# Another spread of the side work over the attention blocks, and two sets of output buffers

### Which function is being tuned?

```python
th = conv1x1(feature_map, w_theta).reshape(B, L, HW)      # L = 64
ph = conv1x1(feature_map, w_phi).reshape(B, L, HW)
g = conv1x1(feature_map, w_g).reshape(B, L, HW)
lat = casual_attention(th, ph, g).reshape(B, L, H, W)     # softmax over 4096 keys
sa_out = gamma_sa * conv1x1(lat, w_o) + feature_map
enc = conv1x1(sa_out, w_theta).reshape(B, L, HW)
phi_c = broadcast(concepts.T)                             # 256 concepts
lat2 = casual_attention(enc, phi_c, phi_c).reshape(B, L, H, W)
out = gamma_moca * conv1x1(lat2, w_o) + sa_out
```

### Which lines change?

Concept blocks are done 1, 2, 2, 1, 1, 1 beside attention blocks 0 to 5, and output blocks 3 and 5 beside blocks 6 and 7. Outputs alternate between two sets of buffers: `resid` with `side_split`, and slot 0 of `x_in` with `cqueries`. The high and low halves of the latents, kept in HBM side by side, are loaded into the 128 partitions by one DMA and no longer by two. The table for blocks with two concept steps is the one of before; the others are new.

```diff
+CONCEPTS_BESIDE = (1, 2, 2, 1, 1, 1, 0, 0)
+OUTPUTS_BESIDE = (0, 0, 0, 0, 0, 0, 3, 5)
+OUTPUTS_START = 6
+SIDE = ("one", "two", "two", "one", "one", "one", "three", "five")
...
+        out_mix = [side_split, cqueries]
+        out_x = [x_in[:, 0, :, :], resid]
...
             def load_parts(view, b, j, to, loaded):
-                for h in range(2):
-                    src = view[h, ds(b, 1), :, block_cols(j)].rearrange("a l n -> (a l) n")
-                    sp.dma_start(raw(to[64 * h:64 * h + 64, :]), src).then_inc(loaded, 16)
+                sp.dma_start(raw(to[:, :]), view[b, :, block_cols(j)]).then_inc(loaded, 16)
...
+            def load_out_x(b, m):
+                sp.wait_ge(out_stored[m % 2], 16 * users(b, m) + FIRST)
+                sp.dma_start(out_x[m % 2][:, :, :], x_view[b, :, :, block_cols(m)]).then_inc(out_x_loaded[m % 2], 16)
...
+                    for m in range(OUTPUT_FROM[j], OUTPUT_FROM[j + 1]):
+                        sp.wait_ge(resid_added, outputs_done(KTILES * ((b - 1) * BLOCKS + m + 1)))
+                        if m + 2 < BLOCKS:
+                            load_parts(mix_load, b - 1, m + 2, out_mix[m % 2], mix_loaded[m % 2])
+                        sp.dma_start(out_view[b - 1, :, :, block_cols(m)], out_x[m % 2][:, :, :])\
+                          .then_inc(out_stored[m % 2], 16)
+                        if m + 2 < BLOCKS:
+                            load_out_x(b - 1, m + 2)
...
+DVE_SIDE = {
+    "one": {
+        6: ("latents",), 10: ("0 enc",), 12: ("0 max 0",), 13: ("0 max 1",), 24: ("0 normalize",)},
...
+    "three": {
+        6: ("latents",), 9: ("0 output 0",), 10: ("0 output 1",), 12: ("0 output 2",), 14: ("0 output 3",),
+        16: ("1 output 0",), 18: ("1 output 1",), 20: ("1 output 2",), 22: ("1 output 3",), 24: ("2 output 0",),
+        26: ("2 output 1",), 28: ("2 output 2",), 31: ("2 output 3",)},
+    "five": {
+        6: ("latents",), 8: ("0 output 0",), 9: ("0 output 1",), 11: ("0 output 2",), 12: ("0 output 3",),
+        13: ("1 output 0",), 14: ("1 output 1",), 15: ("1 output 2",), 17: ("1 output 3",), 18: ("2 output 0",),
+        19: ("2 output 1",), 20: ("2 output 2",), 21: ("2 output 3",), 23: ("3 output 0",), 24: ("3 output 1",),
+        25: ("3 output 2",), 26: ("3 output 3",), 27: ("4 output 0",), 29: ("4 output 1",), 30: ("4 output 2",),
+        31: ("4 output 3",)}}
```

More of the change, by code:

```diff
@@ L1 @@
+import itertools
 import math
@@ L21 @@
 PAIRS = BLOCKS // 2
-HALF = BLOCKS // 2
+CONCEPTS_BESIDE = (1, 2, 2, 1, 1, 1, 0, 0)
+OUTPUTS_BESIDE = (0, 0, 0, 0, 0, 0, 3, 5)
+CONCEPT_FROM = list(itertools.accumulate(CONCEPTS_BESIDE, initial=0))
+OUTPUT_FROM = list(itertools.accumulate(OUTPUTS_BESIDE, initial=0))
+OUTPUTS_START = 6
+SIDE = ("one", "two", "two", "one", "one", "one", "three", "five")
 LEAD = 3
@@ L55, in __init__ @@
         self.parts = parts
-        self.lat_loaded, self.mix_loaded = sem("lat_loaded" + name), sem("mix_loaded" + name)
-        self.resid_loaded = sem("resid_loaded" + name)
-        self.mix_stored, self.out_stored = sem("mix_stored" + name), sem("out_stored" + name)
+        self.lat_loaded = sem("lat_loaded" + name)
+        self.mix_stored = sem("mix_stored" + name)
 def attention_kernel(nc, x, w_thetaphi, w_g, w_o_t, w_o, concepts_t, concepts, gamma_sa, gamma_moca, consts, out):
@@ L70, in attention_kernel @@
     out_view = out.rearrange("b (k p) n -> b p k n", p=PART)
[L74 to L79, removed]
+    lat_dram = nc.dram_tensor("lat_scratch", (BATCH, 2, PIXELS * LATENT), fp32).ap()
+    mix_dram = nc.dram_tensor("mix_scratch", (BATCH, 2, PIXELS * LATENT), fp32).ap()
+    lat_store = lat_dram.rearrange("b h (j s p c) -> b j p h s c", j=BLOCKS, s=SUBS, p=PART)
+    mix_store = mix_dram.rearrange("b h (j s p c) -> b j p h s c", j=BLOCKS, s=SUBS, p=PART)
+    lat_load = lat_dram.rearrange("b h (l n) -> b (h l) n", l=LATENT)
+    mix_load = mix_dram.rearrange("b h (l n) -> b (h l) n", l=LATENT)
     ctx = ExitStack()
@@ L210, in attention_kernel, with users @@
         raw = lambda ap: ap.bitcast(fp32)
+        out_mix = [side_split, cqueries]
+        out_x = [x_in[:, 0, :, :], resid]
+        mix_loaded = [sem(f"mix_loaded{i}") for i in range(2)]
+        out_x_loaded = [sem(f"out_x_loaded{i}") for i in range(2)]
+        out_stored = [sem(f"out_stored{i}") for i in range(2)]
+        def users(b, m):
+            return b * (BLOCKS // 2) + m // 2
         tail_banks = [side_bank, max_bank]
@@ L314, in load_parts @@
             def load_parts(view, b, j, to, loaded):
-                for h in range(2):
-                    src = view[h, ds(b, 1), :, block_cols(j)].rearrange("a l n -> (a l) n")
-                    sp.dma_start(raw(to[64 * h:64 * h + 64, :]), src).then_inc(loaded, 16)
+                sp.dma_start(raw(to[:, :]), view[b, :, block_cols(j)]).then_inc(loaded, 16)
             def store_parts(view, b, j, parts, stored):
                 for h in range(2):
[L321 to L326, removed]
+                    sp.dma_start(view[b, j, :, h, :, :], raw(parts[:, h, :, :])).then_inc(stored, 16)
             def store_lat(b, j):
@@ L348, in attend @@
                     load_next(b, j)
[L349 to L353, removed]
-                        store_lat(b, j - 1)
[L355 to L360, removed]
-                        sp.wait_ge(lanes[0].mix_stored, 32 * BLOCKS * b + FIRST)
[L362 to L376, removed]
@@ new lines, in attend @@
+                if j > 0 and not (side and j < OUTPUTS_START):
+                    store_lat(b, j - 1)
+                for m in range(CONCEPT_FROM[j], CONCEPT_FROM[j + 1] if side else CONCEPT_FROM[j]):
+                    sp.wait_ge(enc_ready, (b - 1) * BLOCKS + m + 1)
+                    if m < BLOCKS - 1:
+                        load_parts(lat_load, b - 1, m + 1, side_split, lanes[0].lat_loaded)
+                    if m == CONCEPT_FROM[j] and j > 0:
+                        store_lat(b, j - 1)
@@ new lines, in attend @@
+                if side:
+                    for m in range(CONCEPT_FROM[j], CONCEPT_FROM[j + 1]):
+                        store_mix(b - 1, m)
+                    if j == OUTPUTS_START - 1:
+                        if not is_last(b):
+                            sp.wait_ge(x_low_pool, (b + 1) * BLOCKS + 1)
+                            sp.wait_ge(x_low_dve, (b + 1) * BLOCKS + 1)
+                        load_out_x(b - 1, 0)
+                        load_out_x(b - 1, 1)
+                        sp.wait_ge(lanes[0].mix_stored, 32 * BLOCKS * b + FIRST)
+                        load_parts(mix_load, b - 1, 0, out_mix[0], mix_loaded[0])
+                        load_parts(mix_load, b - 1, 1, out_mix[1], mix_loaded[1])
+                    for m in range(OUTPUT_FROM[j], OUTPUT_FROM[j + 1]):
[6 more added lines that the diff above has]
+                            load_out_x(b - 1, m + 2)
@@ L382, in batch @@
                 if not is_last(b):
+                    sp.wait_ge(out_stored[0], 16 * users(b, 0) + FIRST)
                     load_x_ahead(b + 1, 0)
@@ L411, in _ @@
             tail_lat(0)
-            sp.wait_ge(lanes[0].out_stored, 16 * (BATCH - 1) * BLOCKS + FIRST)
+            for stored in out_stored:
+                sp.wait_ge(stored, 16 * users(BATCH - 1, 0) + FIRST)
             sp.wait_ge(probs_used, BATCH * BLOCKS * KEYTILES)
@@ L480, in attend @@
                     split_probs(b, j, t)
-                    for step in (POOL_CONCEPTS if j < HALF else POOL_OUTPUTS).get(t, ()):
+                    for step in POOL_SIDE[SIDE[j]].get(t, ()):
                         if step == "latents":
@@ L485, in attend @@
                         elif side:
-                            m = 2 * j + int(step[0])
+                            m = CONCEPT_FROM[j] + int(step[0])
                             mix_low_step((b - 1) * BLOCKS + m, m)
@@ L546, in lat_high_step @@
                 if b > 0:
-                    act.wait_ge(lanes[0].mix_stored, 32 * ((b - 1) * BLOCKS + min(BLOCKS, 2 * (j + 1))) + FIRST)
+                    act.wait_ge(lanes[0].mix_stored, 32 * ((b - 1) * BLOCKS + CONCEPT_FROM[j + 1]) + FIRST)
                 nc.scalar.activation(parts[:, 0, :, :], kept(j), ACT.Copy).then_inc(lat_high, 1)
@@ L596, in attend @@
                     exp_scores(b, j, t)
-                    for step in (ACT_CONCEPTS if j < HALF else ACT_OUTPUTS).get(t, ()):
+                    for step in ACT_SIDE[SIDE[j]].get(t, ()):
                         if step == "sums":
@@ L659, in _ @@
             out_gain = float(1.0 / math.sqrt(LATENT))
-            released = (lat_ready, lat_stored, clat_ready, lanes[0].mix_stored, lanes[0].out_stored, lat_low, mix_low,
+            released = (lat_ready, lat_stored, clat_ready, lanes[0].mix_stored, out_stored[0], lat_low, mix_low,
                         resid_added, sums_copied, sums_turned, low_ready, values_ready)
-            released += (lanes[1].mix_stored, lanes[1].out_stored)
```

(147 more changed lines are left out.)

### What does the profiler show before the change?

One profiled execution on the slowest core, in us unless ns is written; L12 is line 12 of the kernel. 1 busy time (PEld: TensorE's weight loads), 2 busy tenths in 40 slices (PEclk: granted clock), 3 DMA queues, 4 the chain that ended last, 5 costly groups with the idle time before them and its releaser, 6 DMA issues.

```text
span 3613.3 us, 52790 instructions
## 1 busy us (share of the span) xinstructions
PE 3422.9 (95%) x15816; PEld 2646.8 (73%) x15816; DVE 3131.0 (87%) x5296; ACT 2773.3 (77%) x5121; POOL 2856.2 (79%) x2244
## 2 busy tenths in 40 slices
PE   6999999999899999999899999999999999999985
PEld 5777678777687776877678776787777876787754
DVE  7999689997899968999789987999779997899953
ACT  5888778887788877888678886888778887688861
POOL 2999858997689967899588994889948898589960
PEclk9999999999999999999999999999999999999986
DMA  4000121134212341123401234113331134211346
GB/s 133 7 10 8 36 84 27 45 121 140 62 26 62 113 151 37 33 71 122 144 20 33 82 126 130 27 26 105 121 108 30 42 113 126 59 28 43 122 133 209
DMA packets 263949, 281.30 MB, mean 78 GB/s; under 512 B 144112, under 2 KB 144624, under 8 KB 263664
## 3 DMA queue, kind: packets, MB, share of 16 engines
q1 hardware_dynamic: 263664, 277.92, 25.5%
HBM read 168.82 MB, written 100.66 MB: 75 GB/s over the span
## 4 chain that ended last, share of the span: by engine, by line
PE 67%; POOL 8%; DVE 7%; issue 7%; DMA 5%; ACT 3%; SPq 1%; POOLq 0%; DVEq 0%; ACTq 0%
PE sum_bank L1109 10%; PE score_bank L948 10%; PE score_bank L952 9%; PE sum_bank L1104 9%; PE max_bank L882 9%; POOL probs_low L465 7%; PE score_bank L914 3%; DVE total_bank L764 3%; PE side_bank L1011 3%; PE side_bank L914 2%; DVE tile_max L712 2%; DMA resid<-in_x 1%; DMA out<-resid 1%; PE side_bank L963 1%; PE side_bank L965 1%
## 5 line engine op out<-in xcount | busy, mean ns | idle before, releaser
L465 POOL TENSOR_TENSOR probs_low<-probs,probs_high 128x512 fp32r<-128x512 f32 x2048 | 2617.7, 1305 | 323.7 <-PE sum_bank L1109 228.9
L564 ACT ACTIVATE probs<-score_bank 128x512 f32<-128x512 f32 x2048 | 1232.3, 602 | 461.9 <-PE score_bank L952 361.7
L712 DVE TENSOR_REDUCE tile_max<-max_bank 128x1 f32<-128x512 f32 x1920 | 1302.4, 682 | 135.1 <-PE max_bank L882 123.8
L764 DVE TENSOR_TENSOR total_bank<-total_bank,probs 128x512 f32<-128x512 f32 x1856 | 1281.4, 690 | 41.0 <-ACT probs L564 22.4
L567 ACT ACTIVATE probs_high<-score_bank 128x512 fp32r<-128x512 f32 x2048 | 1229.7, 600 | 0.0
L1109 PE MATMUL sum_bank<-probs_low,values 128*128 128x512 f32 x2048 | 848.5, 414 | 24.6 <-POOL probs_low L465 17.9
L948 PE MATMUL score_bank<-queries,keys_high 128*128 128x512 f32 x2048 | 837.1, 409 | 4.2 <-ACT probs_high L567 2.7
L952 PE MATMUL score_bank<-queries_shift,keys_low 128*128 128x512 f32 x2048 | 814.9, 398 | 2.7 <-ACT queries_shift L553 2.5
L1104 PE MATMUL sum_bank<-probs_high,values 128*128 128x512 f32 x2048 | 817.0, 399 | 0.2 <-ACT sums_t L539 0.2
L882 PE MATMUL max_bank<-keys_high,search_q 128*128 128x512 f32 x1792 | 728.2, 406 | 25.3 <-DVE tile_max L712 24.6
L1109 PEld LDWEIGHTS sum_bank<-probs_low,values 128*128 128x128 f32 x2048 | 385.0, 188 | 211.2 <-POOL probs_low L465 145.5
(11 more groups left out here) (196 smaller groups left out, 3154.1 us busy)
## 6 DMA issues: line engine op xcount, KB each, us to landing
x_in<-in_x SPq DMA_DIRECT2D x66, 1024.0 KB, 5.8
resid<-in_x SPq DMA_DIRECT2D x58, 1024.0 KB, 5.5
out<-resid SPq DMA_DIRECT2D x58, 1024.0 KB, 5.0
lat_scratch<-parts SPq DMA_DIRECT2D x128, 128.0 KB, 2.2
side_split<-lat_scratch SPq DMA_DIRECT2D x120, 128.0 KB, 3.1
mix_scratch<-parts SPq DMA_DIRECT2D x120, 128.0 KB, 2.1
side_split<-mix_scratch SPq DMA_DIRECT2D x112, 128.0 KB, 3.1
search_q<-queries SPq DMA_DIRECT2D x64, 128.0 KB, 2.3
```

Source lines behind the costliest of these rows:

```text
L465: nc.gpsimd.tensor_tensor(probs_low[:, t % NL, :], probs[:, t % NE, :], raw(probs_high[:, t % NE, :]), ALU.subtract).then_inc(probs_low_re ...
L564: nc.scalar.activation(probs[:, t % NE, :], score_bank[t % 2][:, :], ACT.Exp).then_inc(probs_ready, 1)
L712: nc.vector.reduce_max(out, searched[:, :], AX.X).then_inc(max_taken, 1)
L764: nc.vector.tensor_tensor(total[:, :] if t == KEYTILES - 1 else total_bank[:, :], total_bank[:, :], probs[:, t % NE, :], ALU.add).then_inc ...
```

### How fast was the old version?

| | |
|---|---|
| time, median of 3 runs | 3615.22 us (3614.57 to 3616.77) |
| profiled execution: time, span | 3615.12 us, 3613.3 us |
| TensorE (PE) busy | 3422.9 us, 95% |
| VectorE (DVE) busy | 3131.0 us, 87% |
| ScalarE (ACT) busy | 2773.3 us, 77% |
| GpSimd (POOL) busy | 2856.2 us, 79% |
| DMA, mean over the span | 78 GB/s |
| chain of waits by engine | PE 67%, POOL 8%, DVE 7%, issue 7%, DMA 5%, ACT 3% |

### Did it help?

The edit cost 0.62% of the run time.

The changed kernel takes 3636.44 us (median of 4 runs, 3635.51 to 3640.34), against 3614.94 us for the kernel before (median of 4 runs): a ratio of 1.0062, 95% interval 1.0050 to 1.0074. It is slower by 0.6%, where 0.9% faster was forecast. The profiled execution took 3640.34 us, its span is 3638.5 us.

A forecast was written before the change was run, and what follows sets the result against it. It summed block by block, TensorE nearly filling blocks with two concept steps and GpSimd the floor below: 8 us saved, 4 given back, 4 to 5 per batch, about 32 us over seven batches, giving 3583 us, range 3558 to 3608.

The forecast's parts named there:

- Blocks 0 and 3 save 4.5 and 3.5 us: Attention blocks 0 and 3 of a batch with side work: one concept step fewer each saves about 4.5 and 3.5 us.
- GpSimd then holds block 3: Attention block 3, left with one concept step: GpSimd sets its time, near 44.7 us.
- Blocks 4 and 5 stay near 45 us: Attention blocks 4 and 5: two outputs are swapped for one concept step, and the time stays near 45 us.
- Block 6 costs 1 us: Attention block 6: a third output, with four adds and eight matmuls more, costs about 1 us.
- Block 7's added matmuls cost 2 us: Attention block 7: three more outputs bring TensorE to about 43.5 us busy, making the block 2 us longer.
- The two waits on the buffer cost 1 us in all: Block 7, outputs 2 and 3: two output-buffer waits of about 4 us, mostly hidden, charged 1 us in all.
- The outcome that the prediction named on the other side: Block 7: both buffer waits stall TensorE in full, 8 us a batch, about 3632 us; slower given 0.10.
- the buffer term: Block 7's waits for the output buffer's store and reload, charged at 1 us a batch.

### Why was the prediction wrong?

The prediction was 3583 us, in a range of 3558 to 3608; the kernel took 3636.44 us, slower than before. The main cause is the round trip of the output buffer in attention block 7. After an output's last add, the buffer is stored, and only when the store has landed is x loaded into it again: the first such trip took 11.2 us (1277.55 to 1288.70), where the tables leave some six key tiles, 8 us, before VectorE needs the buffer. VectorE waits three times in the block, 11.7 us in the third batch, and TensorE waits behind it. With the reload left out and all else in place, block 7 fell from 50.5 to 42.0 us and the kernel to 3573.2 us; with all bytes moved, but stored and reloaded in halves, of which the first starts two adds earlier, to 43.4 us and 3582.06 us.

Point by point, per batch:

- **Blocks 0 and 3 save 4.5 and 3.5 us: right in size.** They measured 4.8 and 3.4 us (55.7 to 50.9, 48.5 to 45.1). That GpSimd then holds block 3 is not what the trace shows: in the third batch TensorE is busy for 45.19 of that block's 45.50 us and waits 0.3 us for GpSimd, while GpSimd waits 2.2 us for TensorE.
- **Blocks 4 and 5 stay near 45 us: right.** They went from 44.2 to 44.7 us.
- **Block 6 costs 1 us: too low.** It cost 2.9 us (43.1 to 46.0). TensorE waits there 1.6 us, once in each of the seven batches, to put the next block's row of shifts into a PSUM bank that the third output holds until its add. This wait is the same without the reload (11.1 us over the seven batches in both views of waits, of the changed kernel and then without the reload), where block 6 is 46.0 us as well. The rest was not taken apart.

```profile
PE side_bank L908 <- DVE x_in L822: 11.1, 7, 1.6
...
PE side_bank L909 <- DVE x_in L820: 11.1, 7, 1.6
```

- **Block 7's added matmuls cost 2 us: too high.** With five outputs but no reload it took 42.0 us, against 41.2 before with two.
- **The two waits on the buffer cost 1 us in all, "as VectorE has slack there and scores run three tiles ahead": this is the step that failed.** There were three waits, as the fifth output's buffer is due six key tiles after its last use like those of the third and fourth, and with their 11.7 us the block is 8.5 us longer than without the reload (50.5 against 42.0): in the third batch TensorE waited 6.5 us, and its lower clock after a stall cost more (below). The slack of VectorE does not help, because TensorE's next product needs the PSUM bank that VectorE has not emptied. TensorE then stands in its program's order with the score and sum matmuls behind that product. The kernel before hid a single wait of 4.9 us in block 7 (0.8 us of it reached TensorE), but with its two outputs there TensorE was busy for 38.05 of 41.0 us, and with five outputs and no reload for 41.34 of 42.0 us.
- **The outcome that the prediction named on the other side, both waits stalling TensorE in full at 8 us a batch and 3632 us, is close to what happened**, within 5 us; a slower kernel stood with a chance of 0.10. In its own terms it missed a part: there were three waits, and 6.5 of their 11.7 us stalled TensorE.

With halves the measured time is 3582.06 us, and the forecast was 3583 us, but that is luck in part. The forecast had 4 to 5 us less in each of seven batches; with halves the eight blocks of a batch are 2.6 us shorter (373.9 to 371.3, in the slowest of its runs), and without the reload 4.0 us (to 369.9). What made up for it is in no term of the forecast: in the profiled execution without the reload the first batch is 3.5 us shorter than before and the tail 7.9 us; and with the outputs spread two to a block as before, the new buffers and merged loads gained 12 us (3615.58 to 3603.7 us). The sizes for blocks 0, 3, 4 and 5 were right, and the buffer term was worth 7.5 us a batch more than its 1 us, about 52 us in all.

The trace also shows what TensorE does after the longest stall of the third batch's block 7. It stands still from 1296.2 to 1299.1 us, and for 3.4 us from 1300.3 its granted clock is 0.50, the 1.2 GHz level. The windows view of the changed kernel has it, and the timeline of TensorE shows the matmuls:

```profile
1300.30:1303.70 3.40, 3.40 (x10) 2.64 (x9) 3.00 (x5) 1.93 (x4) 1.28 (x1) 0.50 0.31 56
```

```profile
1295.58 0.40 PE L1124 MATMUL sum_bank<-probs_high,values 128*128 128x512 f32 x1
1295.81 0.39 PE L1129 MATMUL sum_bank<-probs_low,values 128*128 128x512 f32 x1
1299.14 0.50 PE L1036 MATMUL side_bank<-side_split,w_ot_high 128*128 128x512 f32 x1 [2.94 <-DVE x_in L822]
...
1300.18 0.51 PE L1124 MATMUL sum_bank<-probs_high,values 128*128 128x512 f32 x1
...
1300.90 0.63 PE L1036 MATMUL side_bank<-side_split,w_ot_high 128*128 128x512 f32 x1
1301.33 0.63 PE L1039 MATMUL side_bank<-side_split,w_ot_low 128*128 128x512 f32 x1
...
1303.83 0.40 PE L1039 MATMUL side_bank<-cqueries,w_ot_low 128*128 128x512 f32 x1
```

A matmul starts every 0.23 us before the stall and every 0.43 us in that stretch. Nine starts from 1300.18 us on take 3.65 us, where 0.23 us each would make 2.07, so the lower clock costs some 1.6 us beyond the stall itself, an estimate from this timeline. Block 7 of the changed kernel has one or two such stretches in each of the seven batches, and without the reload it has none. The Trainium skill, "TensorE: Matmul & The Clock Gate", section "Wait — 56ns, not 53.3ns?", states 426.7 ns between starts of 512 columns at the lower clock and 215.7 ns at the higher. The trace agrees on the first (0.43 us); at the higher it has 0.23 us here.

The Trainium skill, "Trainium Kernel Development and Optimization", section "Best Practices", says to double-buffer so that transfers overlap with compute. The runs agree only where a buffer's trip fits between its uses. With two outputs to a block as before, VectorE's waits on the reload, 6.9 us in blocks 5 to 7 of the third batch with one set, are gone with two sets (and the merged loads), though blocks 4 to 7 gained only some 0.6 us a batch by it; five outputs in one block outran the two sets.

The Trainium skill, "DMA: Bandwidth & Descriptors", section "Anatomy of one DMA — SWDGE (gpsimd) path", says that DMA engines don't wait on semaphores and that the wait is the issuing sequencer's. The trace agrees: SyncE stood at the reload's line for its stores four times in the 50 us around block 7, 22.6 us by the view of waits.

```profile
SPq L350 <- DMA out<-x_in: 11.4, 2, 6.5
SPq L350 <- DMA out<-resid: 11.2, 2, 6.4
```

### What carries over to other kernels?

A buffer that is stored and then filled again has a period: the work on it, the store's landing, the reload's landing. Compare that with the distance between its uses at the densest place of the schedule, not on average; here 11 to 14 us stood against 8. And before a wait is written off against slack, follow who waits behind it: an engine with time to spare still stalls the one that bounds the block, if that one needs its PSUM bank next; splitting the buffer's transfers so that the trip begins after half of the work took block 7 from 50.5 to 43.4 us here.

### What did the runs show of the hardware?

Stores and reloads in two halves did not land in half the time. The 1,024 KB ones took 5.2 to 6.7 us to land (medians, the changed kernel's page), and the 512 KB ones 4.3 to 5.4 us. In block 7 the second half of a store was issued 0.5 to 2.4 us after the first, which was still in flight, so this is not the time of a half by itself:

```profile
resid<-in_x SPq DMA_DIRECT2D x30, 1024.0 KB, 5.8
out<-x_in SPq DMA_DIRECT2D x30, 1024.0 KB, 6.7
out<-resid SPq DMA_DIRECT2D x30, 1024.0 KB, 5.2
```

```profile
resid<-in_x SPq DMA_DIRECT2D x56, 512.0 KB, 5.3
out<-x_in SPq DMA_DIRECT2D x56, 512.0 KB, 5.4
out<-resid SPq DMA_DIRECT2D x56, 512.0 KB, 4.3
```

Most of what the halves gained should thus come from the earlier start of the first half; this was not tried by itself.
